# Cross attention in two layers: score shifts on four quarters of the array, two results in other banks, opening and last batch rebuilt

### Which function is being tuned?

```
# layer 0 (rgb = x, geo = g, transposed to tokens x channels)
attn = softmax(einsum('bhni,bhnj->bhij', q, k) * scale)
out  = einsum('bhnd,bhde->bhne', v, attn)
x = (rgb + out_p2r @ proj_p2r.T) + (geo + out_r2p @ proj_r2p.T)
# layer 1 (q, k, v all from ctx)
scores = einsum('bnqhd,bnkhd->bnhqk', qh, kh) * scale + where(mask > 0, 0, NEG)
out = einsum('bnhqk,bnkhd->bnqhd', softmax(scores), vh)
out = (out @ W_out.T + b_out).T * masks + x
y = (out - mean(out)) * rsqrt(var(out) + EPS)
```

### Which lines change?

- The shift: in place of one 128x128 product per bank of SC (two per step), two 64x64 products per bank, so that the four of a step lie on four quarters. For this the second max bank holds its two parities of keys in swapped halves (`side`). The shift waits for the scores of its step.
- S goes to the first max bank, QA to free columns of the denominators' bank; neither takes part in the rotation of misc any more. The max scores of step 3 wait for the eviction of S.
- Opening: the zeroing of tiles is divided between engines, the splits of the q and k weights come first on VectorE, VectorE spreads one of the first two maxima, the second max scores come after the first shift, and a copy of the scatter matrix falls away.
- Last batch: the last output products accumulate into the banks of y0 and y1, the second half in two quarters; the mask is multiplied in before them; y1 is made after the last denominators; the last reciprocals are broadcast with an f32 product without the split; the result is stored in two halves.

```diff
+ELSEWHERE = ["S", "QA"]
+S_HOME, QA_HOME = MX[0][:, 0:2 * C], DN[:, 2 * CH:2 * CH + 2 * C]
...
+            def side(e, r):
+                return e if r == 0 else 1 - e
...
 def max_scores(at, s):
                         ins = pe.matmul(MX[r][o, C * c:C * c + C], qb[k, par, tokens(s, c)],
-                                        slots(Kz[par][k, :, tokens(s, c)], e), start=False, stop=True, skip_group_check=True)
+                                        slots(Kz[par][k, :, tokens(s, c)], side(e, r)), start=False, stop=True, skip_group_check=True)
...
 def shift(at, s):
                 n = NQ * at.par + s
+                past(pe, raw_scores, at, 4 * NQ, 0, 4 * s + 4)
                 for r in range(RG):
-                    past(pe, m_ready, at, 2 * NQ, 0, 2 * s + r + 1)
-                    pe.matmul(SC[:, r], bones[:].rearrange("p c k -> p (c k)"), mex[:, n % 2, r].rearrange("p h q -> p (h q)"),
-                              start=False, stop=True, skip_group_check=True).then_inc(sc_ready, 1)
+                    past(pe, m_ready, at, 2 * NQ, 0, 2 if at.b() == 0 and s == 0 else 2 * s + r + 1)
+                    for e in range(2):
+                        m = side(e, r)
+                        rows = slice(CH * m, CH * m + CH)
+                        ins = pe.matmul(SC[CH * e:CH * e + CH, r], bones[rows, m], mex[rows, n % 2, r].rearrange("p h q -> p (h q)"),
+                                        start=False, stop=True, skip_group_check=True)
+                    ins.then_inc(sc_ready, 1)
...
 def layer0(at, name):
                 if name == "S":
                     evicted(pe, at, "A")
-                    pe.matmul(dst[:, 0:C], Asb[:, 0, :], WL0[:, 2, :], start=True, stop=True)
-                    ins = pe.matmul(dst[:, C:2 * C], WL0[:, 3, :], Asb[:, 1, :], start=True, stop=True)
+                    past(pe, mx_taken, at, 2 * NQ, 0, 2 * 2 + 1)
+                    pe.matmul(S_HOME[:, 0:C], Asb[:, 0, :], WL0[:, 2, :], start=True, stop=True)
+                    pe.matmul(S_HOME[:, C:2 * C], WL0[:, 3, :], Asb[:, 1, :], start=True, stop=True).then_inc(s_made, 1)
+                    return
                 if name == "QA":
                     past(pe, l0_turned, at, 2, 0, 2)
-                    pe.matmul(dst[:, 0:C], ET[:, 0, :], WL0[:, 4, :], start=True, stop=True)
-                    ins = pe.matmul(dst[:, C:2 * C], ET[:, 1, :], WL0[:, 5, :], start=True, stop=True)
+                    past(pe, rden_done, at, 2, 0, 1)
+                    pe.matmul(QA_HOME[:, 0:C], ET[:, 0, :], WL0[:, 4, :], start=True, stop=True)
+                    pe.matmul(QA_HOME[:, C:2 * C], ET[:, 1, :], WL0[:, 5, :], start=True, stop=True).then_inc(qa_made, 1)
+                    return
...
 TensorE, body
                 if at.b() == B:
-                    broadcast(before(LAST), 1, LAST)
-                    last_product(1)
+                    end = before(LAST)
+                    last_first(end)
+                    last_broadcast()
+                    last_y(end)
+                    last_second(end, 0)
+                    last_second(end, 1)
                     return
                 for s in range(NQ):
                     scores(at, s)
+                    if s == 2:
+                        past(pe, s_out, at, 1, 0, 1)
                     if (s + 1 < NQ or more) and (back or s):
                         max_scores(*ahead(at, s))
...
 VectorE, opening
+            dve.wait_ge(qk_in, 16)
+            dve.tensor_copy(Wh[:], WQKV[:, 0:2, :]).then_inc(wh_ready, 1)
+            dve.wait_ge(wh_ready, 1)
+            dve.tensor_tensor(Wl[:], WQKV[:, 0:2, :], as32(Wh[:]), ALU.subtract).then_inc(wh_ready, 1)
...
                     maxima(At(0), 0)
+                    dve.wait_ge(mx_taken, 2)
+                    widen(At(0), 0, 1)
```

More of the change, by code:

```diff
@@ L37 @@
 BACK = ["wo0", "wo1"]
-END = ["wo0", "rb1", "wo1"]
 OUTS = {"V0": 2, "V1": 2}
+ELSEWHERE = ["S", "QA"]
 FIRST = 3 * C + 2 * D + CH + 2 * CH + HR + 5
-THIRD = C + 4 * C + 4
+THIRD = C + 4 * C
+QT = HALF // 2
 def names_of(b):
@@ L48, in names_of @@
     if b == B:
-        return END
-    return [name for name in ORDER if not (b == 0 and name in BACK) and not (b == B - 1 and name in FRONT)
+        return []
+    return [name for name in ORDER if name not in ELSEWHERE and not (b == 0 and name in BACK) and not (b == B - 1 and name in FRONT)
             and not (b > 0 and name == "bo")]
@@ L86, in program @@
         gather = third[:, 0:C].rearrange("p (n m) -> p n m", n=4)
-        lower = third[:, 5 * C:5 * C + 1]
-        scatter = sb("scatter", [C, 4, C], F32R)
+        scatter = third[:, C:5 * C].rearrange("p (n m) -> p n m", n=4)
         WO = sb("WO", [C, C])
@@ L132, in program @@
         R = sb("R", [C, T])
-        maskb = sb("maskb", [C, T])
-        stats, last_stats = sb("stats", [C, 2, 6]), sb("last_stats", [C, 2, 6])
+        maskb, last_mask = sb("maskb", [C, T]), sb("last_mask", [C, T])
+        stats, last_stats = sb("stats", [C, 2, 6]), sb("last_stats", [C, 4, 6])
         mv = sb("mv", [C, 2])
@@ L152, in program @@
         wo_in = sem("wo_in")
-        setup = sem("setup")
+        setup, wh_ready = sem("setup"), sem("wh_ready")
         setup_pool = sem("setup_pool")
@@ L171, in program @@
         mx_ready, mx_taken, m_ready = sem("mx_ready"), sem("mx_taken"), sem("m_ready")
+        raw_scores = sem("raw_scores")
         sc_ready, exp_done = sem("sc_ready"), sem("exp_done")
@@ L176, in program @@
         normalised = sem("normalised")
-        rden_done, rc_high, rc_split = sem("rden_done"), sem("rc_high"), sem("rc_split")
+        rden_done = sem("rden_done")
+        last_mask_in, masked_first = sem("last_mask_in"), sem("masked_first")
+        last_pv, last_raw, last_rb, last_norm = sem("last_pv"), sem("last_raw"), sem("last_rb"), sem("last_norm")
+        last_part, last_added = sem("last_part"), sem("last_added")
         wo_high, wo_rest = sem("wo_high"), sem("wo_rest")
@@ L235, in program, with last_home @@
         START, LAST = At(-1), At(B)
+        def last_home(k):
+            return misc[uses[B - 1, "y1"][0]][:, 0:QT] if k == 0 else MX[1][:, 0:QT]
         def nxt(at):
@@ L349, in body @@
                     store(LAST)
-                    past(sp, normed, LAST, 1, 0, 0)
-                    sp.dma_start(out[B - 1], last_R).then_inc(stored, 16)
+                    for j in range(2):
+                        past(sp, normed, LAST, 1, 0, j)
+                        cols = slice(HALF * j, HALF * j + HALF)
+                        sp.dma_start(out[B - 1][:, cols], last_R[:, cols]).then_inc(stored, 16)
                     return
@@ L369, in body @@
                     if at.b() == 0:
-                        sp.wait_ge(zeroed_act, 1)
+                        sp.wait_ge(zeroed_act, 3)
                     past(sp, cast_k, at, 2, 1, 2)
@@ L389, in body @@
                         sp.dma_start(Qz[n][h::HR, h, :], qs[h::HR, :]).then_inc(q_spread[n], 16)
-                if back:
+                if back and not is_last(at):
                     evicted(sp, at, "wo1")
                     load_mask(at.b())
+                if at.b() == 1:
+                    sp.dma_start(last_mask[:], mask[B - 1].to_broadcast([C, T])).then_inc(last_mask_in, 16)
                 if has_front(at):
@@ L396, in _ @@
             batches(body)
-            sp.wait_ge(stored, 16 * B)
+            sp.wait_ge(stored, 16 * (B + 1))
         @block.gpsimd
@@ L412, in spread_max @@
                 n = NQ * at.par + s
-                for r in range(RG):
+                for r in range(1 if at.b() == 0 and s == 0 else RG):
                     past(pool, mx_taken, at, 2 * NQ, 0, 2 * s + r + 1)
@@ L429, in split_od, with mask_first @@
                 nc.gpsimd.tensor_tensor(Odl[:, j], On[:, j], as32(Odh[:, j]), ALU.subtract).then_inc(od_split, 1)
+            def mask_first(at):
+                pool.wait_ge(last_mask_in, 16)
+                past(pool, raw_out, at, 2, 0, 1)
+                nc.gpsimd.tensor_tensor(On[:, 0], On[:, 0], last_mask[:, 0:HALF], ALU.mult).then_inc(masked_first, 1)
             def root(at):
@@ L460, in body @@
                     split_od(before(at), 1)
+                if is_last(at):
+                    mask_first(at)
                 spread_max(at, 3)
@@ L476, in _ @@
             act.wait_ge(zero_ready, 1)
-            nc.scalar.copy(Kz1[:], zero[:, :, None].to_broadcast([C, HR, T])).then_inc(zeroed_act, 1)
+            nc.scalar.copy(Vz[:, 1], zero[:, :, None, None, None].to_broadcast([C, NC, HP, 2, D])).then_inc(zeroed_act, 1)
+            nc.scalar.copy(Kz1[:, 0:2], zero[:, :, None].to_broadcast([C, 2, T])).then_inc(zeroed_act, 1)
             act.wait_ge(first_in, 16)
@@ L546, in layer0 @@
                     past(act, l0_turned, at, 2, 0, 2)
+                    past(act, qa_made, at, 1, 0, 1)
                     for d in range(2):
-                        ins = nc.scalar.mul(QAsb[:, d, :], src[:, d * C:d * C + C], rs0[:, d:d + 1])
```

(133 more changed lines are left out.)

42 lines of the change are left out of this document (15 added, 27 removed).

### What did one profiled run look like?

How to read it: one execution, slowest core, us unless ns; L and a number is a source line. 1 busy time by engine, 2 the same in 40 slices (tenths; PEclk the granted TensorE clock), 3 DMA queues, 4 the chain that set the end, 5 groups by cost and what they waited for, 6 DMA issues and landing times.

```text
span 442.9 us, 18216 instructions
## 1 busy us (share of the span) xinstructions
PE 421.0 (95%) x7718; PEld 313.2 (71%) x7718; DVE 323.4 (73%) x586; ACT 274.0 (62%) x645; POOL 271.0 (61%) x263
## 2 busy tenths in 40 slices
PE   8899899999999999999999999999999999999981
PEld 3667668777686777767777776867777777776750
DVE  7966667777677677867867786777767677775865
ACT  8584655757475674756667475665747557575540
POOL 5834575674565766567575747657565586746670
PEclk9999999999999999999999999999999999999996
DMA  7724635437564364746555463553756554354222
GB/s 230 288 81 121 196 127 196 166 124 239 168 189 165 120 225 153 246 135 184 178 172 194 154 241 126 165 196 125 237 170 196 175 176 173 129 197 150 105 73 95
DMA packets 29480, 75.09 MB, mean 170 GB/s; under 512 B 4376, under 2 KB 8856, under 8 KB 29400
## 3 DMA queue, kind: packets, MB, share of 16 engines
q1 hardware_dynamic: 29400, 73.93, 50.1%
HBM read 51.70 MB, written 10.42 MB: 140 GB/s over the span
## 4 chain that ended last, share of the span: by engine, by line
PE 86%; DVE 7%; issue 3%; DMA 2%; POOL 1%; ACT 0%; POOLq 0%; SPq 0%; DVEq 0%
PE sc L1007 14%; PE pv L1032 8%; PE sc L1015 7%; PE dn L1046 7%; PE misc L884 7%; PE misc L921 6%; PE misc L928 6%; PE misc L894 6%; PE misc L885 5%; PE misc L886 5%; PE mx L997 3%; PE mx L993 3%; DVE Vz L717 2%; PE misc L903 2%; PE misc L900 1%
## 5 line engine op out<-in xcount | busy, mean ns | idle before, releaser
L416 POOL TENSOR_TENSOR mex<-nmx,i2b 128x512 bf16<-128x512 bf16 x128 | 134.1, 1068 | 106.1 <-DVE nmx L753 106.1
L568 ACT ACTIVATE PT<-sc,nb 128x256 f32<-128x256 f32 x256 | 108.9, 474 | 99.3 <-PE sc L1015 98.9
L753 DVE TENSOR_REDUCE nmx<-mx 128x8 bf16<-128x512 f32 x128 | 82.2, 684 | 17.6 <-PE mx L997 17.2
L1007 PE MATMUL sc<-Qz,ks 64*64 64x128 f32 x2048 | 70.6, 275 | 0.2 <-issue 0.2
L1007 PEld LDWEIGHTS sc<-Qz,ks 64*64 64x64 f32 x2048 | 55.2, 132 | 12.8 <-issue 12.8
L429 POOL TENSOR_TENSOR Odl<-On,Odh 128x512 fp32r<-128x512 f32 x30 | 40.0, 1334 | 28.6 <-DVE Odh L782 28.6
L1032 PEld LDWEIGHTS pv<-PT,Vz 128*32 128x32 f32 x2048 | 31.6, 109 | 22.4 <-ACT PT L568 12.1
L294 POOL TENSOR_TENSOR Gl<-G,Gh 128x512 fp32r<-128x512 f32 x32 | 40.1, 1273 | 5.2 <-DVE Gh L792 5.2
L1032 PE MATMUL pv<-PT,Vz 128*32 128x64 f32 x2048 | 42.2, 222 | 0.5 <-ACT PT L568 0.5
L424 POOL TENSOR_TENSOR R<-R,Y 128x512 f32<-128x512 f32 x30 | 38.2, 1276 | 5.5 <-DVE R L643 5.5
L1046 PE MATMUL dn<-PT,third 128*32 128x128 f32 x1024 | 40.5, 274 | 0.9 <-issue 0.6
(11 more groups left out here) (122 smaller groups left out, 812.9 us busy)
## 6 DMA issues: line engine op xcount, KB each, us to landing
XT<-xT_in SPq DMA_DIRECT2D x16, 512.0 KB, 5.7
GT<-gT_in SPq DMA_DIRECT2D x16, 512.0 KB, 6.7
X<-x_in SPq DMA_DIRECT2D x16, 512.0 KB, 3.5
maskb<-mask_in SPq DMA_DIRECT2D x16, 512.0 KB, 4.8
rbs<-kept SPq DMA_DIRECT2D x31, 256.0 KB
G<-g_in SPq DMA_DIRECT2D x15, 512.0 KB, 4.5
Qz<-qs SPq DMA_DIRECT2D x60, 128.0 KB, 3.1
y_out<-R SPq DMA_DIRECT2D x15, 512.0 KB, 5.6
```

Source lines behind the costliest of these rows:

```text
L416: nc.gpsimd.tensor_tensor(mex[:, n % 2, r], nmx[:, n % 2, r, :, None].to_broadcast([C, 2 * HR, CH]), i2b[:, None, :].to_broadcast([C, 2 * ...
L568: nc.scalar.activation(PT[:, n % 2, c].rearrange("p (r a) q -> p r (a q)", r=RG), SC[:, :, C * c:C * c + C], ACT.Exp, bias=nb[:, col:col + ...
L753: nc.vector.tensor_reduce(nmx[:, n % 2, r, :], MX[r][:].rearrange("p (h k) -> p h k", k=CH), AX_X, ALU.max, negate=True).then_inc(mx_taken, 1)
L1007: pe.matmul(SC[o, r, C * c:C * c + C], ks[k, par, tokens(s, c)], slots(Qz[par][k, :, tokens(s, c)], e), start=(c == 0), stop=False, skip_g ...
```

### What were the times without the change?

| | before |
|---|---|
| median of 3 runs | 447.19 us (445.69 to 447.85) |
| the profiled execution | 445.07 us, span 442.9 us |
| mean granted clock of TensorE | 0.992 |
| busy: TensorE, VectorE, ScalarE, GpSimd | 421.0, 323.4, 274.0, 271.0 us |
| chain that ended last | TensorE 86%, VectorE 7%, issue 3%, DMA 2% |

### What did the forecast say?

The prediction took TensorE to bound the kernel. Shifts 16, S's bank 4, QA's wait -5, opening 2 and end 3 summed to 20 us, so 447 becomes 427 us, between 419 and 437.

### Faster or slower?

The kernel now needs 3.5% less time.

The median fell from 446.44 us (four executions of the kernel before, one more than in the table ahead) to 431.75 us; the ratio to the kernel before is 0.9654, with a 95% interval of 0.9605 to 0.9703. One execution of the changed kernel (442.81 us) and one of the experiment with the shifts alone (448.59 us) ran at a lower clock; the medians include them and the ratios leave them out.

The account below looks back on a forecast made before the run.

Parts of the forecast that it names:

- TensorE's stream sets the time: Whole kernel: TensorE is busy for 95% of the span, so shortening its stream shortens the time unless another engine's chain leads.
- The shifts: Mask shift in each of 64 quarter-batches: four 64x64 products replace two full-array ones, gaining 0.25 us each, 16 us.
- S and QA in other banks: With S in another bank, its wait for the eviction of V1 goes: 3.8 us in all, 4 in the sum.
- QA waiting for the turned exponentials: TensorE reaches QA sooner than its turned tile is ready, waiting 0.2 to 0.4 us per batch: 5 us given back.
- Opening and end: Opening: one spread moves to VectorE, weight splits leave the chain, 2 us; end: shorter chain, products under the reciprocal, 3 us.
- The way to the other side: Layer 0's softmax and third max scores' wait for S's eviction run 1.5 us late per batch: 450 us; slower: chance 0.04.

### Why the prediction came out at the right size, with wrong terms

The kernel took 431.75 us; 427 us was forecast, between 419 and 437. That the size was right is luck: two terms were far off, in opposite directions. The gain of about 15 us has three causes of like size, and no single one carries it: the quarter shifts alone give 4.6 us, the other banks for S and QA alone 5.6 us, and the rebuilt opening and last batch alone 5.5 us, which multiply to the measured ratio. A step, below, is a quarter of a batch, and the shift is the product in each step that subtracts the maxima from the scores.

- **That TensorE's stream sets the time** was right. TensorE's busy time fell by 13.1 us and the span by 12.8 us, while the busy time of the other engines did not fall.
- **The shifts, 16 us forecast, 4.6 us measured.** The forecast cut the shift from 0.54 to 0.22 us and let "a tenth of that" come back "as a gap before the next full-array product". This is the step that failed. The shift itself shrank as forecast, from 0.54 to 0.22 us. But 0.20 us, not a tenth of 0.32 us, came back in the full-array product behind it, which went from 0.23 to 0.43 us. Each step so gained 0.12 us, not 0.25 us. With only one of the two full-array shifts kept, which streams the same 512 columns, a step with nothing but a shift changed gained 0.21 to 0.22 us; the difference lies in the load of the next product's weights, 0.19 us long, which a full-array shift covers and the quarters do not. The 0.54 us before already held one change from quarters to the full array, with the shift's own short load (0.10 us); it was wrong to read all above the quarters' 0.22 us as gain. The load that lies bare is now 0.19 instead of 0.10 us long, which is nearly the difference between the two savings. The Trainium skill, "TensorEngine Tiling (Array Packing)", section "Tiling Modes", says that a change of tiling mode drains the engine; the trace agrees, with a load that starts 0.32 us after a shift that streams for 0.22 us. That the load lies bare behind that drain is read from the loads in the traces of three kernels; its length was not varied by itself.
- **S and QA in other banks, about 1 us lost forecast (4 won, 5 given back), 5.6 us won.** The wait of S for V1's eviction went as forecast, but half of it was taken by a wait for exponentials, so that the step with S gained 0.13 us with the new banks alone. The forecast looked only at the list of waits of matmuls and missed that q1, the next batch's query product, waited in 15 batches for the eviction of QA (up to 0.5 us in the weight loads' own list); without it the step with QA gained 0.28 us.
- **QA waiting for the turned exponentials, 5 us forecast.** The forecast let TensorE come to QA 0.8 us sooner and the turned tile 0.3 us sooner. The wait hardly came. With shift and banks both changed, the step with QA takes 6.51 us, where 6.84 - 0.28 - 0.12 = 6.44 us would be the sum of both: at most 0.07 us per batch, about 1 us. Counted from the start of a steady batch, TensorE came to QA only 0.4 us sooner, since the shifts and the lost wait gave so much less, and the tile was turned 0.2 us sooner. With one full-array shift in the old banks the step with QA gained 0.09 us where others gained 0.21 to 0.22 us, since QA waited there.
- **Opening and end, 5 us forecast, 5.5 us measured.** The end gave 2.4 us of the forecast 3. The opening gave nearly the 2 us forecast, but in another place: 0.5 us before the first scores, and 1.5 us at the start of the second batch, because the split of the output weights had moved. Of the first half microsecond a part was lost again within the first batch (with opening and last batch alone it took 28.88 instead of 28.65 us): the first denominators start at 20.96 us instead of 21.11 us, still behind VectorE's spread of the first keys. About 1.2 us of the 5.5 us are, in the profiles, stalls of TensorE (told below) that the kernel before had and the one with this rebuild alone had not; that they belong to the rebuild is not shown.
- **The way to the other side**, that layer 0's softmax and the wait for S's eviction run late by 1.5 us in every batch, did not come: the third max scores follow the scores with no gap in the chain of the changed kernel.

The errors partly cancelled: 11 us too much for the shifts, 7 us too little for the banks.

### What carries over to other kernels?

When a full-array product is cut into tiles, price it together with the product that follows: here the next full-array weights loaded only once the tiles were done, and since nothing covered that load, 0.20 of the 0.32 us saved came back. Count the changes between tilings, and ask of each which load stands first behind it. For banks in rotation, read the waits of the weight loads as well as those of the matmuls, and take what a product waits for out of the rotation; then look for the next wait in the same step, since the length of the step is the measure, not the sum of a list.

### What did the runs show of the hardware beyond that?

**Stalls of TensorE with no releaser.** In five of the six profiles TensorE stands still for up to two microseconds, in the middle of a group of equal products or ahead of one, and the profile names only "issue". Two from the changed kernel, and one from the quarter shifts alone (timeline):

```profile
206.40 0.64 PE L1118 MATMUL dn<-PT,third 128*32 128x128 f32 x13 [0.86 <-issue]
...
343.05 0.35 PE L1060 MATMUL mx<-Kz,qb 64*64 64x128 bf16 x10 [1.02 <-issue]
```

```profile
375.52 0.41 PE L1026 MATMUL sc<-mex,bones 64*64 64x512 bf16 x4 [2.11 <-issue]
```

Over batches 2 to 15 the profile exceeds 14 steady batches (and the wait of 1.4 to 1.7 us that the second batch has where the opening is the old one) by 1.3 us in the kernel before, by 5.0 us in the changed one, by 6.3 us with the quarter shifts alone, by 3.4 us with the other banks alone, by 3.5 us with one full-array shift, and by 0.1 us with opening and last batch alone. In the profiled execution of the shifts alone this is more than the 3.1 us that are missing between 64 x 0.12 = 7.7 us and the measured 4.6 us. The two kernels with quarter shifts have most of it, and also more instructions for TensorE (7857 in the changed one against 7718), but two kernels without them have more than half as much, so with one profile each the stalls cannot be put down to the change.

The traces do show what the stalls coincide with. A queue that the page calls instruction, q8, moves 1.00 MB before and 1.03 MB after, in 61 and 63 transfers of 16 KB each, some 6.5 us apart. After the opening, the six profiles have 21 stalls of TensorE of 0.17 us and more that are put down to "issue", and each of the 21 ends 2.2 to 3.0 us after the start of such a transfer, a stretch that covers an eighth of the time. For the stall of 2.11 us it is this one (DMA of the quarter shifts alone, window from 373.2 to 374.4 us):

```profile
q8 instruction: 1, 0.02, 4.6%
```

So TensorE seems to have stood without instructions. This is a coincidence in time that no run varied, and why a transfer should come too late stays open.

**A slower spread on VectorE beside GpSimd.** The four multiplications that spread the first keys took 1.14 us with GpSimd idle, 1.59 us when they overlapped the end of a GpSimd pass, and 2.31 us when they started in the middle of one (timelines, the first two groups of before, the last of after):

```profile
7.70 1.14 DVE L731 TENSOR_SCALAR Kz<-kb,first 128x512 bf16<-128x512 bf16 x4
...
17.43 2.68 POOL L294 TENSOR_TENSOR Gl<-G,Gh 128x512 fp32r<-128x512 f32 x2
...
19.46 1.59 DVE L731 TENSOR_SCALAR Kz<-kb,first 128x512 bf16<-128x512 bf16 x4
```

```profile
17.66 2.57 POOL L303 TENSOR_TENSOR Gl<-G,Gh 128x512 fp32r<-128x512 f32 x2
...
18.59 2.31 DVE L784 TENSOR_SCALAR Kz<-kb,first 128x512 bf16<-128x512 bf16 x4
```

VectorE came to the spread 0.9 us sooner after the change and finished 0.15 us sooner. The Trainium skill, "SBUF — State Buffer", section "SBUF: two separate sides", says that VectorE and GpSimd share a pair of ports that one instruction holds exclusively; the trace agrees, by these three durations. Taken singly, each multiplication that was held up ended 0.15 us after the GpSimd instruction beside it: in the kernel before at 20.26 us, against 20.11 us, in the changed one at 19.09 and 20.38 us, against 18.94 and 20.23 us. ScalarE ran a copy at the same time only in the last two cases, so it is not needed for the effect.
